# A Mamba block on one core: z computed in its own batch, output products of the last batch moved in among its sums

## What was changed

The z products of batch b + 1 no longer stand at the end of batch b but in batch b + 1, between its first chunks. Since xn of a batch is then still in use while the next is made, xn has two slots; the ring of diagonals has one slot less. The products `in` and `o` are placed at other positions and paces. In the last batch the output sums lie in the two work banks and the products of chunks 0 to 2 are placed ahead of the last unit; the transpositions of its last two chunks go to the y banks. The last group's product is made in two halves, and its sum starts after the first half.

```diff
--- before.py
+++ after.py
@@ -45,7 +45,7 @@
     LR = P // LANES
     SETS = N // STATES
     SET_BUFS = 4 // STATES
-    RS = SETS + 2
+    RS = SETS + 1
 
     RA, RH, RP = 6, 3, 4
     RU, RT, RW = 2 * C, 2 * C, 6
@@ -86,7 +86,7 @@
         minus_half = sb("minus_half", [P, KT])
         rstd = sb("rstd", [P, KT])
         dtu = sb("dtu", [P, 2, T])
-        xn = sb("xn", [P, DC, T])
+        xn = sb("xn", [P, 2, DC, T])
         u = sb("u", [P, RU, T])
         xdbl = sb("xdbl", [E_DBL, T])
         bc_rows = sb("bc_rows", [P, SETS, KT, STATES])
@@ -239,7 +239,7 @@
             first = b == 1
 
             def pair(p):
-                return front + 2 * p + (6.1 if first else 1.1)
+                return front + 2 * p + (6.1 if first else 0.6)
 
             ln = -85.5 if first else front - 6
             put(ln, "dve", "stats", 0, b)
@@ -250,7 +250,10 @@
             if b + 1 < BATCHES:
                 put(pair(2), "sp", "load_x", b + 1)
             for c in range(C):
-                put_shared(pair(2 + 2 * c), "in", c, b, 3.5, pace=2)
+                if first:
+                    put_shared(pair(2 + 2 * c), "in", c, b, 3.5, pace=2)
+                else:
+                    put_shared(front + 3.6 + 4.6 * c, "in", c, b, 2.6, pace=1.2)
             put_shared(pair(13.5), "xp", 0, b, 7.4, pace=2)
             put_shared(pair(17), "bct", 0, b, 1.2)
             put(pair(17) + 1.2, "sp", "scatter", 0, b)
@@ -263,13 +266,11 @@
             for c in range(C):
                 put(soft + 2 + 1.7 * c, "pool", "dtu", c, b)
                 put_shared(soft + 4 + 1.7 * c, "du", c, b, 1.2)
-            for k in range(KT):
-                put_shared(pair(22 + 2 * k), "z", k, b, 2.2)
             for s in range(SETS):
                 put(front + 48 + 0.1 * s if s < 2 else front + 50 + 2 * (s - 2) + 2, "sp", "diag", s, b)
 
         def silu_at(b):
-            return b * U + (15 if b == 0 else 24 if b + 1 < BATCHES else 8)
+            return b * U + (15 if b == 0 else 24)
 
         def silu(b):
             pos = silu_at(b) + 0.02
@@ -284,8 +285,10 @@
             put(pos + 0.4, "act", "exp_table")
 
         def epilogue(front, b):
+            for k in range(KT):
+                put_shared(front + 5.9 + 4.6 * k, "z", k, b + 1, 2.2, pace=1.2)
             for i in range(DC):
-                put_shared(front + (21.1, 43.3)[i], "o", i, b, 3.8, "dve")
+                put_shared(front + (26.1, 44.3)[i], "o", i, b, 8, "dve", pace=2)
 
         first_prologue()
         for b in range(BATCHES):
@@ -298,6 +301,7 @@
         def group_no(b, c, j):
             return (b * C + c) * J + j
 
+        last = BATCHES - 1
         for b in range(BATCHES):
             for c in range(C):
                 q = b * C + c
@@ -316,15 +320,18 @@
                     put(STATES * (no - SET_BUFS + 1) + 0.05 if no >= SET_BUFS else -3 + 0.1 * no, "pe", "dbu", b, c, s)
                 done = max((q + 1) * PASS + SUM_LAG + 1.4, silu_at(b) + 3)
                 put(done, "dve", "gate", b, c)
-                put_shared(done + 1.1, "yt", c, b, 1.2)
+                if b < last or c < C - 2:
+                    put_shared(done + 1.1, "yt", c, b, 1.2)
+                else:
+                    put_stage(done + 1.1, "yt", c, b)
+                    put(done + 2.3, "act", "yt", c, b)
         put(4, "sp", "zero")
         for b in range(BATCHES):
             for j in range(J):
                 put(-1 if b == 0 else (b * C - 1) * PASS + 2 * j + 5, "sp", "load_c", j, b)
-        last = BATCHES - 1
         for c in range(C):
             for i in range(DC):
-                put(UNITS + (SUM_LAG + 1 if c < C - 1 else SUM_LAG + 5) + 0.1 * c + 0.01 * i, "pe", "o", i, last, c)
+                put(UNITS + (-5.9, -3.9, -1.9, SUM_LAG + 5)[c] + i, "pe", "o", i, last, c)
         for i in range(DC):
             put(UNITS + 20 + i, "dve", "o", i, last)
             put(UNITS + 20 + i, "sp", "o", i, last)
@@ -365,7 +372,11 @@
                 continue
             kind, j, b = what[:3]
             if kind == "o" and b == last:
-                bank_of[kind, j, b] = spare[j]
+                bank_of[kind, j, b] = work_ps[j][:]
+                previous[kind, j, b] = holder[j]
+            elif kind == "yt" and (kind, j, b) not in bank_no:
+
+                bank_of[kind, j, b] = y_ps[j % 2][:]
                 previous[kind, j, b] = None
             elif b == 0 and (kind, j) in own:
                 bank_of[kind, j, b] = own[kind, j]
@@ -570,11 +581,11 @@
                         if b == 0 and j == 1:
                             pe.wait_ge(mod_ready, 1)
                     pe.wait_ge(taken["xt"], nth("xt", step, b))
-                    op = nc.tensor.matmul(ps, lhsT=w_x[:, step, j * P:(j + 1) * P], rhs=xn[:, step, :], start=first, stop=final)
+                    op = nc.tensor.matmul(ps, lhsT=w_x[:, step, j * P:(j + 1) * P], rhs=xn[:, b % 2, step, :], start=first, stop=final)
                 elif kind == "z":
                     if first:
                         pe.wait_ge(loaded_w_z, 16)
-                    op = nc.tensor.matmul(ps, lhsT=xn[:, step, j * P:(j + 1) * P], rhs=w_z[:, step, :], start=first, stop=final)
+                    op = nc.tensor.matmul(ps, lhsT=xn[:, b % 2, step, j * P:(j + 1) * P], rhs=w_z[:, step, :], start=first, stop=final)
                 elif kind == "xp":
                     if first:
                         pe.wait_ge(loaded_w_xp, 16)
@@ -605,8 +616,6 @@
                 elif kind == "o":
                     if first:
                         pe.wait_ge(loaded_w_out, 16)
-                        if b == last:
-                            pe.wait_ge(scan_done, UNITS)
                     pe.wait_ge(taken["yt"], nth("yt", step, b))
                     op = nc.tensor.matmul(ps, lhsT=w_out[:, step, j * P:(j + 1) * P], rhs=yg_cols[:, b % 2, step, :],
                                           start=first, stop=final)
@@ -660,9 +669,9 @@
                     g = group_no(b, c, j)
                     if g < G - 1:
                         pe.wait_ge(prod_ready, g + 1)
-                    else:
-                        pe.wait_ge(prod_last, 1)
                     for n in range(2):
+                        if g == G - 1:
+                            pe.wait_ge(prod_last, n + 1)
                         for k in range(KT):
                             op = nc.tensor.matmul(y_ps[(b * C + c) % 2][:, k * P:(k + 1) * P],
                                                   lhsT=prod[:, g % RP, n, k * P:(k + 1) * P], rhs=ident[:], is_transpose=True,
@@ -731,9 +740,9 @@
                 act.wait_ge(made[kind], nth(kind, j, b))
                 if kind == "xt":
                     act.wait_ge(mod_ready, 1)
-                    if b > 0:
-                        act.wait_ge(made["z"], nth("z", KT - 1, b - 1))
-                    nc.scalar.activation(xn[:, j, :], ps, ACT.Identity, scale=ln_scale[:, j, b:b + 1],
+                    if b >= 2:
+                        act.wait_ge(made["z"], nth("z", KT - 1, b - 2))
+                    nc.scalar.activation(xn[:, b % 2, j, :], ps, ACT.Identity, scale=ln_scale[:, j, b:b + 1],
                                          bias=ln_shift[:, j, b:b + 1]).then_inc(taken["xt"], 1)
                 elif kind == "in":
                     if q >= RU:
@@ -890,9 +899,9 @@
                     g = group_no(b, c, j)
                     dve.wait_ge(scan_done, 2 * g + 2)
                     dve.wait_ge(sum_done, g - RP + 1)
-                    nc.vector.tensor_tensor(prod[:, g % RP].rearrange("p n t -> p (n t)"),
-                                            h[:, g % RH].rearrange("p n t -> p (n t)"), c_rep[:, j, :],
-                                            ALU.mult).then_inc(prod_last, 1)
+                    for n in range(2):
+                        nc.vector.tensor_tensor(prod[:, g % RP, n, :], h[:, g % RH, n, :], c_rep[:, j, n * T:(n + 1) * T],
+                                                ALU.mult).then_inc(prod_last, 1)
                 elif what[0] == "gate":
                     b, c = what[1:]
                     q = b * C + c
```

## The program it belongs to

```python
# x: (4, 512, 256); DI = 512, N = 16, DT_RANK = 64
xn = layernorm(x) * (1 + scale) + shift              # scale, shift, gate from cond
x_in, z = split(einsum('bsd,ed->bse', xn, in_proj_w))  # 512 columns each
u = silu(causal_conv4(x_in) + conv_b)
dt_r, B, C = split(einsum('bsd,ed->bse', u, x_proj_w), [64, 80])
dt = softplus(einsum('bsr,dr->bsd', dt_r, dt_proj_w) + dt_proj_b)
h[t] = h[t-1] * exp(dt[t] * A) + dt[t] * u[t] * B[t]   # per channel, 16 states
y = sum_n h[n] * C[n] + u * D_param
y = y * silu(z)
out = x + gate * einsum('bsd,ed->bse', y, out_proj_w)
```

## The kernel as it stood

| | before |
|---|---|
| time, median of 3 | 457.97 us (455.93 to 459.21) |
| profiled execution: time, span | 458.94 us, 457.2 us |
| TensorE (PE) busy | 429.9 us, 94% |
| VectorE (DVE) busy | 372.1 us, 81% |
| GpSimd (POOL) busy | 324.4 us, 71% |
| ScalarE (ACT) busy | 287.2 us, 63% |
| chain that ended last, TensorE's share | 46% |

### One profiled run, no edit

One profiled execution on the slowest core, in us unless ns is written; L12 is line 12 of the kernel. 1 busy time (PEld: TensorE's weight loads), 2 busy tenths in 40 slices (PEclk: granted clock), 3 DMA queues, 4 the chain that ended last, 5 costly groups with the idle time before them and its releaser, 6 DMA issues.

```text
span 457.2 us, 8951 instructions
## 1 busy us (share of the span) xinstructions
PE 429.9 (94%) x3624; PEld 312.3 (68%) x3624; DVE 372.1 (81%) x399; ACT 287.2 (63%) x406; POOL 324.4 (71%) x155
## 2 busy tenths in 40 slices
PE   8898998899998999999999799999999999999996
PEld 5334776676675776677678676677667887786872
DVE  2568998889789899978569789997758899898881
ACT  4449685696784655866855465594866678566410
POOL 2013985698787867687688667686788899799770
PEclk9899999899999999999999799999999999999999
DMA  8409600002456300001099300001048700000201
GB/s 279 168 13 362 228 2 0 1 1 8 141 160 208 94 1 1 24 4 5 29 249 235 111 0 2 2 24 6 1 141 253 223 8 1 24 1 1 70 0 47
DMA packets 29112, 35.79 MB, mean 78 GB/s; under 512 B 15184, under 2 KB 17872, under 8 KB 29072
## 3 DMA queue, kind: packets, MB, share of 16 engines
q1 hardware_dynamic: 29072, 35.23, 25.5%
HBM read 30.80 MB, written 4.42 MB: 77 GB/s over the span
## 4 chain that ended last, share of the span: by engine, by line
PE 46%; DVE 18%; POOL 9%; issue 8%; ACT 5%; POOLq 1%; DVEq 0%; ACTq 0%
PE dbu_ps L654 15%; PE y_ps L667 13%; DVE h L886 13%; POOL prod L514 9%; DVE u L849 4%; PE work_ps L577 3%; PE work_ps L611 3%; PE work_ps L582 3%; PE work_ps L592 2%; PE dbu_ps L611 2%; DVE x_sb L839 1%; ACT sz L711 1%; PE work_ps L604 1%; PE y_ps L632 1%; PE work_ps L573 1%
## 5 line engine op out<-in xcount | busy, mean ns | idle before, releaser
L514 POOL TENSOR_TENSOR prod<-h,c_rep 128x1024 f32<-128x1024 f32 x127 | 298.7, 2370 | 81.8 <-DVE h L886 67.2
L886 DVE TENSOR_TENSOR_SCAN h<-d_a,dbu_ps 128x512 f32<-128x512 f32 x256 | 293.2, 1201 | 27.5 <-PE dbu_ps L654 25.5
L792 ACT ACTIVATE d_a<-dt,a_neg 128x512 f32<-128x512 f32 x256 | 177.2, 718 | 91.7 <-DVE h L886 91.2
L654 PEld LDWEIGHTS dbu_ps<-diag,dtu_rows 64*128 64x128 f32 x2048 | 127.5, 188 | 60.9 <-issue 37.7
L654 PE MATMUL dbu_ps<-diag,dtu_rows 64*128 64x128 f32 x2048 | 151.7, 286 | 14.5 <-DVE h L886 13.0
L667 PE MATMUL y_ps<-ident,prod 128*128 128x128 f32 x1024 | 139.6, 280 | 1.0 <-POOL prod L514 1.0
L667 PEld LDWEIGHTS y_ps<-ident,prod 128*128 128x128 f32 x1024 | 113.0, 142 | 27.9 <-issue 14.3
L577 PE MATMUL work_ps<-w_z,xn 128*128 128x512 f32 x60 | 30.3, 605 | 0.0
L849 DVE SCALAR_TENSOR_TENSOR u<-work_ps,vec,u 128x511 f32<-128x511 f32 (+2 forms) x36 | 26.4, 735 | 3.5 <-ACT u L742 3.1
L573 PE MATMUL work_ps<-xn,w_x 128*128 128x512 f32 x48 | 26.3, 631 | 0.0
L520 POOL TENSOR_TENSOR rstd<-var_eps,minus_half 128x4 f32<-128x4 f32 x4 | 4.6, 1146 | 29.7 <-DVE var_eps L835 29.6
(11 more groups left out here) (90 smaller groups left out, 259.0 us busy)
## 6 DMA issues: line engine op xcount, KB each, us to landing
c_rep<-c_dram SPq DMA_DIRECT2D x32, 512.0 KB, 5.2
diag<-diag_dram SPq DMA_DIRECT2D x48, 128.0 KB, 4.3
x_sb<-in_x_rows SPq DMA_DIRECT2D x4, 512.0 KB, 3.5
xt_sb<-in_x_cols SPq DMA_DIRECT2D x4, 512.0 KB, 3.6
diag_dram<-diag SPq DMA_DIRECT2D x16, 128.0 KB, 7.0
out_cols<-xt_sb SPq DMA_DIRECT2D x8, 256.0 KB, 2.1
diag<-in_ada_w SPq DMA_DIRECT2D x3, 512.0 KB, 6.4
w_x<-in_in_x_w SPq DMA_DIRECT2D x1, 512.0 KB, 6.9
```

Of the source, the lines that this page charges most:

```text
L514: nc.gpsimd.tensor_tensor(prod[:, g % RP].rearrange("p n t -> p (n t)"), h[:, g % RH].rearrange("p n t -> p (n t)"), c_rep[:, j, :], ALU.m ...
L654: op = nc.tensor.matmul(bank[:, k * P:(k + 1) * P], lhsT=rows[lane, k, :], rhs=diag[lane, (b * SETS + j) % RS, k].rearrange("p t n -> p (t ...
L792: nc.scalar.activation(d_a[:, i % RA, :], dt[:, q % RT, :], ACT.Exp, scale=a_neg[:, a_col:a_col + 1]).then_inc(da_ready, 1)
L886: nc.vector.tensor_tensor_scan(h[:, g % RH, n, :], d_a[:, i % RA, :], dbu, 0.0, ALU.mult, ALU.add).then_inc(scan_done, 1)
```

## Expected

TensorE was taken to set the pace mid-kernel and be nearly full at the end; 0.5 (end) + 0.3 (halved product) + 4.2 (z into gaps) = 5.0 us, from 458.0 to 453.0 us, range 447.0 to 457.5 us.

## Measured

New time over old: 1.0347, so slower.

The changed kernel takes 473.45 us (median of 4 runs, 472.71 to 474.43), the kernel before in the same job 457.38 us: 1.0347 of before, 95% interval 1.0319 to 1.0375. It is 16 us slower.

A forecast was written before the change was run, and what follows sets the result against it.

The forecast's parts named there:

- z leaves a full stretch and goes to where the gaps are: Batch borders: 6.9 us of z per batch fills two thirds of a 2 to 3 us gap at three borders, 4.2 us.
- The way to slower: Last batch: z lands on a chain without slack, up to 6.9 us added less 1 us, 464 us; slower chance 0.07.
- The two-bank ring and the smaller ring of diagonals are neutral: Buffers: the two-bank ring and the smaller ring of diagonals were taken as neutral, with no term in the sum.
- The end: End of last batch: moved output products delay the last sum some 4.2 us, gate and handover become exposed; gain 0.5 us.
- the 4.3 us between the gate and the last transposes: Kernel end: 450.56 minus 446.30 us, an apparent gain not counted, as the products now stand among the last sums.
- the halved product: Last group's product in two halves: 0.3 us gained, since the queue on TensorE hides most of it.

The follow-up runs named there:

- the kernel with the rings alone: Kernel before with two slots of xn, nine diagonal slots instead of ten and the later last silu of z, nothing moved: 457.36 us, 0.9989 of before.

## Looking back

### Why the prediction was wrong

The kernel got 3.5% slower, 457.4 to 473.5 us, where 453.0 us was forecast.

**The main cause.** The change takes the z products and the output products of the earlier batches, which TensorE did partly while VectorE set the pace, and puts them where TensorE had almost no room. Half of z's products, 10.3 us of TensorE, were worth 3.3 us at the old place (6.3 us in its own stretches, of which a lower clock took back about 3 us) and 12.0 us at the new one. With all products the move of z alone took the kernel to 468.1 us, 10.4 us more; with half of them left out on both sides it cost 1.9 us. So what costs is the amount of work at the new place, and hardly the order. The output products stood among the convolution's taps, which run on VectorE: with z and them put back the changed kernel took 460.6 us, with z alone put back 467.5 us, so their new place, pace and bank time together cost 6.9 us. The two costs don't add up fully: z costs 10.4 us alone and 6.0 us on top of the rest. In part that is because z then fills a gap that the output products left. In units 80 to 87 (a unit is one scan on VectorE, 64 to a batch) TensorE was busy 10.94 of 13.90 us with z put back and 15.01 of 15.40 us in the changed kernel, 4.1 us of work for 1.5 us of time.

**The step that failed: z leaves a full stretch and goes to where the gaps are.** The forecast saw TensorE busy 20.00 us in 220 to 240 us and with 3.02 us of gaps in 240 to 260 us, took the second for the start of a batch, and counted two thirds of such a gap as filled at three borders, 4.2 us (two thirds of 2 to 3 us three times is 4.0 to 6.0 us). Cut by units, the gap belongs to the last eight units of the old batch, 239.7 to 254.5 us: TensorE 12.01 of 14.80 us, VectorE 14.73, with the layer norm of the batch after next. Part of z stood there already. At the border of batches 2 and 3 there is no gap (TensorE 11.30 of 11.30 us in the last eight units). The new places lie behind the borders, where TensorE was busy 23.90 of 24.40 us in units 64 to 79 and 12.81 of 13.00 us in units 80 to 87, and in batch 3, which z alone made 5.3 us longer. Instead of 4.2 us gained, moving z cost 10.4 us. The relief in the places that z left was real, but small where VectorE had the layer norm. With z moved alone it was 2.0 us at the first border, 3.5 us at the second and 6.3 us at the third, for 6.9 us of work each, and behind the first border alone units 64 to 95 grew by 11.0 us, some 2 us of them by the clock.

**The way to slower was seen but not weighed.** The forecast named a way to slower, z landing on a chain without slack with no relief ahead of it, but for the last batch only and with 464 us, and gave slower by over 1% a chance of 0.07. With z moved alone batch 3 became 5.3 us longer, as that way had it, but so did batch 1, by 7.4 us. Batch 2 got 0.9 us shorter against a kernel before whose clock fell there for 2.7 us; against the kernel with the rings alone, which does the same work as the one before, it got 1.8 us longer.

**"The two-bank ring and the smaller ring of diagonals are neutral" left a term out.** Two slots of xn, nine diagonal slots and the later silu are neutral: alone they gave 457.4 us. But the new places of `in` and of the output products never got a term of their own, and those of the output products, with their bank time, cost 6.9 us. With z and the output products put back 3.1 us remain (460.6 against 457.5). The rings and the new end alone are neutral, so as far as is known these 3.1 us go with the new places of `in` and the half unit by which the rest of the preparation of batches 2 and 3 was shifted; no run had those alone.

**The end was about right.** The forecast did not count the 4.3 us between the gate and the last transposes as a gain, since the same products then stand among the last sums, and gave 0.8 us with the halved product. Alone the new end gave 457.7 us, 1.0001 of before (0.9973 to 1.003), an interval too wide to tell 0.8 us from nothing. The gate waits 4.33 us for the sums instead of 1.19 us.

**The clock is a smaller part.** Lost clock, one minus the mean granted clock times the span, averages 7.2 us over the four executions of the changed kernel, and 4.6 and 3.4 us over 13 and 16 executions of the kernel before. That is at most some 4 us of the 16, and less where TensorE was not needed. In the traces it falls around pauses of TensorE behind VectorE, in both kernels; the change makes these pauses longer (5.54 us instead of 1.86 us ahead of unit 64, 4.33 us instead of 3.02 us around unit 128).

The Trainium skill, "Perfetto Trace Analysis", section "Optimization Strategy", says that the most-contended engine can change over time within a kernel, and that such regimes may gain by being interleaved. The traces agree: VectorE is busy 16.34 of 16.80 us in one stretch and TensorE 16.10 of 16.10 us in another, and once the work of TensorE was taken out of the first, TensorE was busy 10.42 of 16.60 us there and the kernel was slower.

### What to carry to other kernels

Before moving work of the busiest engine, cut the trace at the same pieces of work on both sides (here the scan units), not at round times, and ask of each stretch which engine holds it. Here work was nearly free where another engine was full and cost all of its time or more where its own engine was full, so a mean of 94% says little about either. A gap between two batches belongs to one of them: find the scan at which it ends before work is moved into it. A saving behind the last result is none if the moved work must pass the same engine ahead of it. And compare more than one execution before a difference of 2 or 3 us in one stretch is read, as the clock alone can make it.

### What the runs showed of the hardware

A pause of TensorE can cost twice, once as a pause and once by the clock after it. Timeline of the changed kernel at the second border, the normalization on VectorE and the expansion of dt*u*B on TensorE that waited behind it:

```profile
252.30 4.36 DVE L848 TENSOR_SCALAR x_sb<-x_sb,mean_var,rstd 128x256 f32<-128x256 f32 x4
...
259.04 2.08 PE L663 MATMUL dbu_ps<-diag,dtu_rows 64*128 64x128 f32 x16 [4.33 <-DVE h L895]
```

and the clock around it (last three columns: granted clock, DMA share, GB/s):

```profile
250.00:255.00 5.00, 4.37 (x48) 3.68 (x48) 5.00 (x5) 2.17 (x3) 5.00 (x4) 1.00 1.05 318
255.00:260.00 5.00, 0.96 (x8) 0.99 (x10) 5.00 (x7) 1.44 (x2) 1.89 (x2) 0.70 0.70 234
260.00:265.00 5.00, 5.00 (x40) 4.61 (x38) 3.45 (x4) 2.53 (x4) 5.00 (x3) 0.62 0.28 105
```

After 4.33 us without a matmul the sixteen products of an expansion take 2.08 us, against 1.16 us elsewhere, and the granted clock of the next 5 us is 0.62, that is, partly at 1.2 GHz and partly at 2.4 GHz. The Trainium skill, "TensorE: Matmul & The Clock Gate", section "What's actually happening", says that a monitor in the chip sets TensorE's clock by how busy it has been, and the trace agrees, with 0.70 and 0.62 around and behind the pause and 1.00 ahead of it.

The same pause does not always have this price. At the second border the kernel before and the one with the rings alone do the same work and pause equally long:

```profile
254.72 2.08 PE L654 MATMUL dbu_ps<-diag,dtu_rows 64*128 64x128 f32 x16 [3.02 <-DVE h L886]
```

in the first, and in the second

```profile
256.19 1.16 PE L654 MATMUL dbu_ps<-diag,dtu_rows 64*128 64x128 f32 x16 [3.00 <-DVE h L886]
```

The next 5 us had a granted clock of 0.50 in the first and 1.00 in the second. The pauses of 5.54 to 5.57 us ahead of unit 64, one in each of the four traces with z moved, were all followed by an expansion of 2.08 us.
